# Eight-core attention megakernel: a third wide buffer, placements queued ahead of the shift row, units weighted in twos, maxima spread from the third slot

**Trace summary.** One profiled execution on the slowest core, in us unless ns is written; L12 is line 12 of the kernel. 1 busy time (PEld: TensorE's weight loads), 2 busy tenths in 40 slices (PEclk: granted clock), 3 DMA queues, 4 the chain that ended last, 5 costly groups with the idle time before them and its releaser, 6 DMA issues. The chain is left out here.

```text
span 658.6 us, 6910 instructions; the slowest of 8 cores (653.2 to 658.6 us)
## 1 busy us (share of the span) xinstructions
PE 565.0 (86%) x2302; PEld 277.2 (42%) x2302; DVE 437.6 (66%) x814; ACT 280.4 (43%) x462; POOL 332.9 (51%) x158
## 2 busy tenths in 40 slices
PE   1757899798799879869987996999998997999885
PEld 0434453343354334324433542444334454544453
DVE  7658579679269647926973792664127768888475
ACT  2545444344334424533442443343443312788621
POOL 9300858759567846855785776676961200000000
PEclk9957999899989979998997999899997899999999
DMA  8092811820740271073017106200000000000000
GB/s 215 36 204 92 190 65 43 188 77 1 168 127 1 49 175 65 0 158 112 1 33 159 65 0 145 48 1 1 1 0 0 1 0 1 0 1 1 1 1 16
DMA packets 15957, 40.27 MB, mean 61 GB/s; under 512 B 3617, under 2 KB 6049, under 8 KB 15922
## 3 DMA queue, kind: packets, MB, share of 16 engines
q1 hardware_dynamic: 15922, 39.83, 24.2%
HBM read 6.20 MB, written 0.26 MB: 10 GB/s over the span
## 5 line engine op out<-in xcount | busy, mean ns | idle before, releaser
L575 POOL TENSOR_TENSOR prob_sum<-prob_sum,probs 128x1024 f32<-128x1024 f32 x92 | 245.2, 2666 | 85.8 <-ACT probs L649 79.7
L649 ACT ACTIVATE probs<-ps_s 128x512 f32<-128x512 f32 x256 | 146.5, 597 | 188.3 <-PE ps_s L829 185.2
L721 DVE TENSOR_REDUCE maxima<-ps_p 128x1 f32<-128x512 f32 x224 | 146.6, 683 | 117.8 <-PE ps_p L868 116.4
L837 PE MATMUL ps_o<-probs,v_tm 128*64 128x512 f32 x512 | 143.2, 639 | 0.0
L868 PE MATMUL ps_p<-k_hi_lo,q_hi_twice 128*128 128x512 f32 x224 | 101.4, 467 | 29.3 <-issue 22.9
L828 PE MATMUL ps_s<-q_hi_twice,k_hi_lo 128*128 128x512 f32 x256 | 115.8, 452 | 6.1 <-DMA q_lo_shift<-shift_fm 3.1
L829 PE MATMUL ps_s<-q_lo_shift,k_hi_one 128*128 128x512 f32 x256 | 104.4, 408 | 0.0
L828 PEld LDWEIGHTS ps_s<-q_hi_twice,k_hi_lo 128*128 128x128 f32 x256 | 50.7, 198 | 85.4 <-ACT probs L649 68.9
L868 PEld LDWEIGHTS ps_p<-k_hi_lo,q_hi_twice 128*128 128x128 f32 x224 | 43.0, 197 | 89.9 <-issue 67.3
L575 POOL TENSOR_TENSOR prob_sum<-probs 128x1024 f32<-128x1024 f32 x16 | 38.8, 2422 | 69.1 <-ACT probs L649 69.1
L1703 POOL TENSOR_TENSOR rest_fm<-h_fm_e,x_fm 128x256 f32<-128x256 f32 x2 | 1.4, 724 | 129.4 <-DVE h_fm_e L1732 129.4
(11 more groups left out here) (274 smaller groups left out, 637.0 us busy)
## 6 DMA issues: line engine op xcount, KB each, us to landing
swapped<-rot SPq DMA_DIRECT2D x30, 256.0 KB, 2.4
q_hi_twice<-swapped SPq DMA_DIRECT2D x28, 256.0 KB, 4.4
k_hi_lo<-rot SPq DMA_DIRECT2D x16, 256.0 KB, 5.9
q_lo_shift<-rot SPq DMA_DIRECT2D x16, 256.0 KB, 7.0
k_hi_lo<-swapped SPq DMA_DIRECT2D x14, 256.0 KB, 5.4
k_hi_one<-swapped SPq DMA_DIRECT2D x14, 256.0 KB, 7.4
q_hi_twice<-q_hi_twice SPq DMA_DIRECT2D x4, 256.0 KB, 4.1
x_tm<-in_x SPq DMA_DIRECT2D x2, 256.0 KB, 2.8
```

The lines of the kernel that those rows point to most:

```text
L575: pool.tensor_tensor(prob_sum[c][:], first[:], probs[u % 4][:], ALU.add).then_inc(added, 1)
L649: act.activation(probs[u % 4][:, h], ps_s[:, i % BANKS], ACT.Exp, scale=DH ** -0.5).then_inc(exp_done, 1)
L721: dve.tensor_reduce(maxima[:, c, j:j + 1], ps_p[:, bank], AX.X, ALU.max).then_inc(prep_read[bank], 1)
L837: last = pe.matmul(ps_o[own[h], :], t.v_tm[:, k], probs[u % 4][:, h], start=(k == 0), stop=(k == TT - 1))
```

**Starting point.**

| | before |
|---|---|
| time, median of 3 | 660.88 us (659.29 to 661.57) |
| the profiled execution's own time | 660.43 us |
| its span, slowest core (core 4) | 658.6 us |
| spans of the 8 cores | 653.2 to 658.6 us |
| busy: TensorE, VectorE, GpSimd, ScalarE | 565.0, 437.6, 332.9, 280.4 us |
| exponentials, 128x512 | 256 at 597 ns |
| maxima, 128x512 | 224 at 683 ns |
| sums of probabilities, 128x1024 | 92 at 2666 ns and 16 at 2422 ns |

**Task.**

```python
c_q = h @ w_down_q.T
c_kv = h @ w_down_kv.T
q = (c_q @ w_up_q.T).reshape(b, s, H, DH).transpose(0, 2, 1, 3)
k = (c_kv @ w_up_k.T).reshape(b, s, H, DH).transpose(0, 2, 1, 3)
v = (c_kv @ w_up_v.T).reshape(b, s, H, DH).transpose(0, 2, 1, 3)
q = _apply_rope_subspace(q, DR)
k = _apply_rope_subspace(k, DR)
scores = jnp.einsum('bhqd,bhkd->bhqk', q, k) * scale
attn = jax.nn.softmax(scores, axis=-1)
out = jnp.einsum('bhqk,bhkd->bhqd', attn, v)
out = out.transpose(0, 2, 1, 3).reshape(b, s, H * DH)
out = out @ w_out.T + residual
```

**Patch.** The wide buffers get a third copy (taken by pair modulo 3), and their placement waits for the pass three pairs back. The sync program is cut in three: wide placements, the rest (`q_lo_shift`, `k_hi_one`), and the shift row; from pair 3 on the wide placements of pair m are issued ahead of the shift row of pair m - 1, the rest behind it. The low part of k is formed ahead of that of q, k in slot 37 (40 in pass 1), q in slot 44. From pass 2 on the maxima run four in five slots from slot 2 to 40, and the turn is in slot 43. TensorE weights two units at a time, at the end of each odd unit. Sums, outputs and scalings move some slots, and VectorE's combination of the two halves of the maxima is a reduction. The room that a default DMA scratch area takes is cut to 1024.

```diff
@@ -24,6 +24,7 @@
 I32 = mybir.dt.int32
 
 CORES = 8
+DMA_SCRATCH = 1024
 P = 128
 BATCH, S, D = 4, 1024, 128
 TT = S // P
@@ -336,13 +337,12 @@
         elif n == 1:
             self.maxima = [0] * 9 + [1, 1, 1] * 10 + [1, 1] + [0] * 7
             self.turn, self.project = 42, {14: [(0, 0)], 15: [(0, 1)], 17: [(1, 0)], 18: [(1, 1)]}
-            self.vector = rope_at(2, (), (0, 0)) | rope_at(3, (20, 23, 26, 29, 32, 35), (43, 45))
+            self.vector = rope_at(2, (), (0, 0)) | rope_at(3, (20, 23, 26, 29, 32, 35), (40, 44))
             self.act = {0: [("hi", 2, 0)], 1: [("hi", 2, 1)], 5: [("take", 3, 0)], 6: [("take", 3, 1)], 10: [("hi", 3, 0)], 13: [("hi", 3, 1)]}
         else:
-            self.maxima = [0] * 6 + [1, 1, 1] + [1, 1, 2] * 2 + [1, 1, 1] + [1, 1, 0] * 6 + [1, 1, 2, 1, 1]
-            self.maxima += [0] * (3 * UNITS - len(self.maxima))
-            self.turn, self.project = 42, {11: [(0, 0)], 12: [(0, 1)], 14: [(1, 0)], 15: [(1, 1)]}
-            self.vector = rope_at(n + 2, (18, 21, 24, 27, 30, 33), (43, 45))
+            self.maxima = [0] * 2 + [1, 1, 1, 1, 0] * 7 + [1, 1, 1, 1] + [0] * 7
+            self.turn, self.project = 43, {11: [(0, 0)], 12: [(0, 1)], 14: [(1, 0)], 15: [(1, 1)]}
+            self.vector = rope_at(n + 2, (18, 21, 24, 27, 30, 33), (37, 44))
             self.act = {4: [("take", n + 2, 0)], 5: [("take", n + 2, 1)], 9: [("hi", n + 2, 0)], 12: [("hi", n + 2, 1)]}
         for i in range(2):
 
@@ -367,7 +367,7 @@
     at = {}
     for i, slot in enumerate(rope):
         at.setdefault(slot, []).append((("sin", "cos", "add")[i % 3], m, i // 3))
-    for o, slot in enumerate(lo):
+    for o, slot in zip((1, 0), lo):
         at.setdefault(slot, []).append(("lo", m, o))
     return at
 
@@ -378,14 +378,17 @@
 TAKE_FROM = 4
 LOWEST = float(np.finfo(np.float32).min)
 BLOCK = 32
-SUMS_AT, OUT_AT = (6, 29), (18, 39)
+SUMS_AT, OUT_AT = (11, 35), (21, 46)
 LAST_SUMS_AT, LAST_OUT_AT = (6, 33), (18, 43)
 FIRST_LANE_AT = 47
 LAST_SUMMED = 3
-SCALE_AT = (3, 10)
+SCALE_AT = (4, 12)
+LAST_SCALE_AT = (3, 10)
 
 
 BANKS = 3
+AHEAD = 3
+EARLY_FROM = 3
 
 
 def which_maximum(r):
@@ -424,8 +427,8 @@
     own = [slice(h * DH, (h + 1) * DH) for h in range(2)]
     other = own[::-1]
     shift_row = [other[h].start for h in range(2)]
-    q_hi_twice = [[sb(f"q_hi_twice{p}{h}", [P, S], F32R) for h in range(2)] for p in range(2)]
-    k_hi_lo = [[sb(f"k_hi_lo{p}{h}", [P, S], F32R) for h in range(2)] for p in range(2)]
+    q_hi_twice = [[sb(f"q_hi_twice{p}{h}", [P, S], F32R) for h in range(2)] for p in range(AHEAD)]
+    k_hi_lo = [[sb(f"k_hi_lo{p}{h}", [P, S], F32R) for h in range(2)] for p in range(AHEAD)]
     q_lo_shift = [[sb(f"q_lo_shift{p}{h}", [P, S], F32R) for h in range(2)] for p in range(2)]
     k_hi_one = [[sb(f"k_hi_one{p}{h}", [P, S], F32R) for h in range(2)] for p in range(2)]
     uses = bank_uses()
@@ -484,45 +487,65 @@
                 for i in range(2):
                     sp.dma_start(swapped[o][i:P:2, :], rot[o][1 - i:P:2, :]).then_inc(swapped_in[o], 16)
 
-        later = list(t.w)
-        swap(0)
-        for m in range(PAIRS):
-            p = m % 2
-
+        def place_wide(m):
+
+            wide = m % AHEAD
             sp.wait_ge(hi_done, 2 * m + 1)
-            if m >= 2:
-                sp.wait_ge(qk_done, 2 * UNITS * (m - 1))
-            (q_hi, k_hi), (q_lo, k_lo) = ([x[:].bitcast(F32) for x in xs] for xs in (swapped if m else first_hi, rot))
+            if m >= AHEAD:
+                sp.wait_ge(qk_done, 2 * UNITS * (m - AHEAD + 1))
+            q_hi, k_hi = (x[:].bitcast(F32) for x in (swapped if m else first_hi))
             for h in range(2):
-                sp.dma_start(raw(q_hi_twice[p][h], own[h]), q_hi[own[h]]).then_inc(kept_placed[h], 16)
+                sp.dma_start(raw(q_hi_twice[wide][h], own[h]), q_hi[own[h]]).then_inc(kept_placed[h], 16)
             for h in range(2):
-                sp.dma_start(raw(q_hi_twice[p][h], other[h]), q_hi[own[h]]).then_inc(kept_placed[h], 16)
+                sp.dma_start(raw(q_hi_twice[wide][h], other[h]), q_hi[own[h]]).then_inc(kept_placed[h], 16)
 
             sp.wait_ge(hi_done, 2 * (m + 1))
             for h in range(2):
                 if m == 0:
                     sp.dma_start(k_halves[h][other[h]].bitcast(F32), k_hi[own[h], 0:QC]).then_inc(half_placed[h], 16)
-                sp.dma_start(raw(k_hi_lo[p][h], own[h]), k_hi[own[h]]).then_inc(kept_placed[h], 16)
+                sp.dma_start(raw(k_hi_lo[wide][h], own[h]), k_hi[own[h]]).then_inc(kept_placed[h], 16)
+            sp.wait_ge(lo_done, 2 * m + 1)
+            for h in range(2):
+                sp.dma_start(raw(k_hi_lo[wide][h], other[h]), rot[1][own[h]]).then_inc(lo_placed[h], 16)
+
+        def place_rest(m):
+
+            p = m % 2
+            q_lo, k_hi = rot[0], (swapped if m else first_hi)[1][:].bitcast(F32)
             sp.wait_ge(lo_done, 2 * (m + 1))
             if m < 2:
                 sp.wait_ge(const_set, CONSTS)
-            for h in range(2):
-                sp.dma_start(raw(k_hi_lo[p][h], other[h]), k_lo[own[h]]).then_inc(lo_placed[h], 16)
+            else:
+                sp.wait_ge(qk_done, 2 * UNITS * (m - 1))
             for h in range(2):
                 sp.dma_start(raw(q_lo_shift[p][h], own[h]), q_lo[own[h]]).then_inc(rest_placed[h], 16)
                 sp.dma_start(raw(k_hi_one[p][h], own[h]), k_hi[own[h]]).then_inc(rest_placed[h], 16)
+
+        def place_shift(m):
+
+            bank, before = uses["turn", m]
+            sp.wait_ge(prep_read[bank], before + 1)
+            for h in range(2):
+                row = slice(shift_row[h], shift_row[h] + 1)
+                sp.dma_start(raw(q_lo_shift[m % 2][h], row).rearrange("o (t q) -> o t q", t=TT),
+                             shift_fm[h * TT:(h + 1) * TT, :].bitcast(F32)).then_inc(shift_in, 16)
+
+        later = list(t.w)
+        swap(0)
+        for m in range(PAIRS):
+
+            if 0 < m < EARLY_FROM:
+                place_shift(m - 1)
+            place_wide(m)
+            if m >= EARLY_FROM:
+                place_shift(m - 1)
+            place_rest(m)
 
             for name in later[(m - 1) * len(later) // WEIGHT_PAIRS:m * len(later) // WEIGHT_PAIRS] if 1 <= m <= WEIGHT_PAIRS else ():
                 sp.dma_start(t.w[name][:], d[name]).then_inc(t.weights_in, 16)
             if m + 1 < PAIRS:
                 swap(m + 1)
-
-            bank, before = uses["turn", m]
-            sp.wait_ge(prep_read[bank], before + 1)
-            for h in range(2):
-                row = slice(shift_row[h], shift_row[h] + 1)
-                sp.dma_start(raw(q_lo_shift[p][h], row).rearrange("o (t q) -> o t q", t=TT),
-                             shift_fm[h * TT:(h + 1) * TT, :].bitcast(F32)).then_inc(shift_in, 16)
+        place_shift(PAIRS - 1)
         sp.wait_ge(shift_in, 32 * PAIRS)
         sp.wait_ge(t.weights_in, 16 * len(t.w))
 
@@ -574,7 +597,7 @@
                     first = probs[(u - 1) % 4] if k == 1 else prob_sum[c]
                     pool.tensor_tensor(prob_sum[c][:], first[:], probs[u % 4][:], ALU.add).then_inc(added, 1)
                     for i in range(2):
-                        if n >= 1 - i and u == SCALE_AT[i]:
+                        if n >= 1 - i and u == (LAST_SCALE_AT if n == PAIRS - 1 else SCALE_AT)[i]:
                             scale(2 * n - 1 + i)
 
     def scalar(act):
@@ -687,7 +710,7 @@
             dve.tensor_tensor(rot[o][:], x_cos, swapped[o][:], ALU.add).then_inc(rot_done, 1)
 
         def lo(m, o):
-            dve.wait_ge(hi_done, 2 * m + o + 1)
+            dve.wait_ge(hi_done, 2 * m + 1 + o)
             high = swapped[o][:] if m else first_hi[o][:].bitcast(F32)
             dve.tensor_tensor(rot[o][:].bitcast(F32R), rot[o][:], high, ALU.subtract).then_inc(lo_done, 1)
 
@@ -750,7 +773,7 @@
 
             bank, before = uses["turn", m - 1]
             dve.wait_ge(prep_full[bank], before + 1)
-            dve.tensor_tensor(shift_tm[:], maxima[:, 0], maxima[:, 1], ALU.max).then_inc(max_done, 1)
+            dve.tensor_reduce(shift_tm[:], maxima[:].rearrange("p c j -> p j c"), AX.X, ALU.max).then_inc(max_done, 1)
 
         def add_late(k):
 
@@ -769,7 +792,7 @@
         for o in range(2):
             for part in (rope_sin, rope_add):
                 part(0, o)
-        for o in range(2):
+        for o in (1, 0):
             lo(0, o)
         for n in range(-1, PAIRS):
             step = Step(n)
@@ -812,7 +835,7 @@
             pe.matmul(ps_p[:, bank], t.w_lo[o][:, w], t.c_parts[o][:, at], start=False, stop=True).then_inc(prep_full[bank], 1)
 
         def scores(n, u, h):
-            p = n % 2
+            p, wide = n % 2, n % AHEAD
             c, k = divmod(u, TT)
             i = 2 * (UNITS * n + u) + h
             bank = i % BANKS
@@ -825,7 +848,7 @@
                 pe.wait_ge(lo_placed[h], 16 * (n + 1))
                 pe.wait_ge(rest_placed[h], 32 * (n + 1))
```

(15 more changed lines are left out.)

**After the run.** Faster: a run takes 6.0% less time than it did.

The kernel takes 621.33 us (median) against 661.23 us for the kernel before beside it: ratio 0.9396, 95% interval 0.9364 to 0.9429, that is 39.9 us less. The profiled execution took 620.14 us and its slowest core, core 6, spans 618.3 us.

A forecast was written before the change was run, and what follows sets the result against it. TensorE sets the pace in the middle passes, busy 49.28 of 55.50 us. From 661 us, less 19 (seam wait), 11 (low clock) and 10 (pairing), plus 6 (crowding and late row, less the turn's saving): 627 us, range 614 to 642.

The forecast's parts named there:

- the low clock: Behind the seam wait, about 6 us at low clock cost 2.3 us; five passes regain 5 x 2.3 = 11 us.
- a late shift row: After the turn, 3.2 us of matmuls remain against about 4 for the row: 1 us lost, 5 to 7 times.
- the pairing: Weighting two units together saves eight switches a pass at about 0.2 us each: 1.6 us a pass, some 10 in all.
- The seam wait: TensorE's wait for a pass's first maxima, 22.4 us in all: 19 us gone in the five passes with the new pattern.
- VectorE's crowding: The split of k and the normalisation at slot 36, among the last maxima, cost 1 us, 5 to 7 times.
- The wait for the turn: TensorE's 7 waits for the turn of the shifts, 9.5 us: 4 us saved, though the turn stays late.
- The way to a slower kernel: Shift row behind wide placements, 8 us late at five seams, clock lowered again: 52 us lost, about 677 us; slower: 0.04.

**Why the prediction was right in direction and size, and which of its terms were off.**

Predicted were 627 us (614 to 642) and a faster kernel; measured were 621.33 against 661.23 us. The main mechanism was foreseen; that the sum came within 6 us is in part luck, as terms missed in both directions: the low clock was priced 6 us too low and a late shift row was charged 5 us that it didn't cost, while the pairing was priced 2 us too high and the 5.6 us that pass 1 lost were left out.

**The main cause.** In the kernel before, TensorE stood still behind the seam, the change from one pass to the next, because the wide placements for the next pair (eight transfers, about 11 us) began only there. Now they start in mid-pass, the last is issued ahead of the turn of the shifts, and TensorE no longer waits there: in the five passes with the new pattern this wait was 3.5 to 5.1 us each, 21.1 us together, and is 0.6 us in all. The granted clock of these passes went from 0.94 to 1.00. In the new schedule it takes both the third buffer and the new order of the queue: with the old order alone put back the kernel took 670.23 us (waits of 7.4 to 7.9 us at five seams), with the buffer alone taken away 680.97 us (9.4 us), with both undone 670.79 us (7.5 to 8.0 us). Every one of these is slower than the kernel before. For the two with the old order I put that down to the new schedule, which asks for the first maxima in slot 2 instead of 6 and so waits longer than the 3.5 to 5.1 us of before; the old order with the old slots was not run.

The five passes gained 44.8 us. By the traces that is about 20.5 for the seam wait, 17 for the clock, 8 for the pairing's 0.2 us a switch and 4.9 for the turn, less 5.8 of longer waits for maxima: 44.6.

**The seam wait, predicted at 19 us: right.** It was 20.5 us.

**The low clock, predicted at 5 x 2.3 = 11 us: right mechanism, too small.** Before, each seam was followed by about 6 us at half speed (0.50 from 236.4 to 242 us), which is 3 us of lost work and not 2.3; even the durations from which the prediction read it, 1.98 us against 1.08, make 2.7 of 6 us. The passes have more: 0.06 of 58.2 us is 3.5 us each, about 17 in five. The price of a seam had to be taken from the share of the clock over the whole stretch.

**The pairing of the weights, predicted at 10 us: right mechanism, slightly large.** With the units weighted one by one the kernel took 628.94 us, so it is worth 7.6 us. The price of a switch in and out was right: at full clock TensorE was busy 47.58 us of such a pass and 45.86 with the pairing, 0.2 us for each of eight. But 0.7 us of these 1.7 came back as longer waits for VectorE, the clock (0.97 in most passes with single weights) added something, and in the stretch through pass 1 the pairing lost 3.3 us. After weights a score matmul takes 0.50 us instead of 0.40.
**VectorE's crowding, predicted at about 1 us a pass: right.** In the five passes TensorE's waits for maxima rose from 3.8 to 9.6 us in total, 1.2 each. The longest in a pass, 1.1 us, ends behind the normalisation, which now stands among the last maxima. The low part of k (2.47 us in one piece) follows it, ahead of the last three maxima and so of the turn.

**The wait for the turn, predicted to shrink by 4 us in all: right sum, but the step to it was wrong.** The prediction has the turn stay late since VectorE spends 2.05 us on one small operation, and passes over the reduction that replaces it. That operation waits for GpSimd: with the two-input maximum put back it took 1.48 us and ended with a GpSimd addition, and the kernel took 628.88 us. As a reduction it takes 0.19 us in the midst of an addition. This one line is worth 7.6 us. It paid for the low part of k set in front of the turn: TensorE's wait for the turn, 9.5 us before, is 5.1 with the reduction and 11.5 without it.

**The shift row a microsecond late at each seam, some 5 us: wrong.** The prediction took 4 us from the turn to the row's arrival against 3.2 us of matmuls. The scores started 3.86 us after the turn without a wait at four of the five seams, and lost 0.6 us at the fifth; two matmuls of an output projection, moved to slot 46, stand in between as well. The way to a slower kernel, a row 8 us late behind the placements, did not come about; its terms (661 - 40 + 52 + 6) make 679 us and not 677. With two wide buffers in the new order it did: 9.4 us at each seam and 680.97 us.

**What was left out: pass 1.** The stretch through it grew from 62.9 to 68.5 us, with the clock at 0.90 instead of 0.97, and VectorE's maxima held TensorE for 4.8 us against 1.6. Its longest waits (start, us, engine, operation, idle before):

```profile
121.72 1.04 ACT L635 CAST swapped<-rot 128x1024 fp32r<-128x1024 f32 x1 [5.91 <-DVE rot L710]
123.32 0.79 PE L851 MATMUL ps_s<-q_hi_twice,k_hi_lo 128*128 128x512 f32 x1 [4.68 <-ACT probs L672]
128.45 0.77 PE L891 MATMUL ps_p<-k_hi_lo,q_hi_twice 128*128 128x512 f32 x1 [3.06 <-issue]
```

ScalarE stands 5.91 us until VectorE has rotated pair 2, and the exponentials that TensorE needs come behind that cast; from 122 to 130 us the clock is at half. In the kernel before ScalarE stood 5.75 us at the same place, but TensorE waited 1.7 and 1.5 us with the sums of the pass before in between. This wait for ScalarE is 4.7 to 5.1 us in the kernel after and in all six with a part put back, so neither the early transfers nor the pairing nor the reduction makes it. What is left is what stands in all of them; I suspect the later slots of the sums, but that was not tried. With units weighted one by one the stretch took 65.2 us, so the pairing is 3.3 of its 5.6 us: there the wait for the first maxima is 1.2 us and not 3.1, as before.

**What else carried the gain: the slots of the maxima.** With maxima and turn in the old slots, and everything else as after, the kernel took 643.60 us. Over half of the 39.9 us thus hangs on the new slots, though not by a seam wait, which was gone: maxima crowded against VectorE's other work late in the pass cost 4.9 to 5.6 us of waits a pass in place of 3.4 for maxima and turn together, and the clock fell to between 0.91 and 0.97 in four of the five passes. The parts don't add up (22.3 + 7.6 + 7.6 + 48.9 is far more than 39.9), because each undone part brings waits back, and the clock with them. The early transfers in an otherwise old kernel were not tried, nor the new slots of sums, outputs and scalings, the order of the low parts or the smaller scratch area by themselves.

**What to carry to other kernels.**

When a buffer is added so that transfers can start earlier, look at what stands ahead of them in the queue: behind a late small transfer the free buffer was worth nothing. Here 1.3 us more of TensorE's waits in a pass cost 1.3 us where the granted clock stayed full and 2.8 where it fell; over whole kernels 38.2 us of seam waits cost 48.9 and 47.0 cost 59.6. So spread the waits that remain, and judge a schedule by the clock of each pass. On VectorE, give small operations on the critical path one SBUF input when GpSimd adds at the same time.

**What was unexpected of the hardware.**

- A VectorE maximum of two 128x16 inputs took 1.48 to 2.05 us in the middle passes of two kernels, until a GpSimd addition ended; the same result by a reduction of 128x32 took 0.19 us.
- Identical passes of one kernel fall into two kinds: with the two-input maximum, 52.2 us at a granted clock of 0.96 and 50.6 at 1.00; with single weights, 51.8 at 0.97 and 50.3 at 1.00.
- With maxima and turn in the old slots the clock fell to half (0.50, 1.2 GHz) without any single long wait: TensorE had been busy 3.47 of 8 us, with waits of 1.1 to 2.0 us each.
